# TensorE's sixteen attention heads: a loop of eight turns over two heads, or a straight program

## The chip, the core and the metric

The kernel runs on one core of a Trainium2 chip. The metric is device time in microseconds (us), the median of several runs. A core has engines with programs of their own: TensorE (PE, its weight loads shown as PEld), VectorE (DVE), ScalarE (ACT), GpSimd (POOL) and SyncE (SP, which issues the transfers here). They meet only at semaphores. Each engine's instructions are brought from memory by a transfer queue of their own, q8 in the profile.

## What is computed

A graph attention layer with 16 heads over 2048 nodes, a residual and a layer norm, then a second graph layer with a normalized adjacency, a residual and a norm:

```python
seq = (x @ W_seq).reshape(N, H, DH)                # N = 2048, H = 16, DH = 32
score1 = jnp.einsum('nhd,d->hn', seq, a1)
score2 = jnp.einsum('nhd,d->hn', seq, a2)
scores = leaky_relu(score1[:, :, None] + score2[:, None, :], 0.2)
scores = scores + (1.0 - adj)[None, :, :] * -65500.0
attn = softmax(scores, axis=-1)
hidden = jnp.einsum('hij,jhd->ihd', attn, seq).reshape(N, D_IN) @ W_out + b_out
x = layernorm(x + elu(hidden))
...
A = adj_mat((adj + adj.T) * 0.5)                   # plus identity, both sides by 1/sqrt(degree)
x = layernorm(x + (adj @ A) @ x)
```

## The kernel before, in words

Before the heads, the program projects x, turns the adjacency into `adjT` and prepares `S8`. Behind them it projects the hidden rows (L1036, L1041) and forms the two products of the second layer (L1071).

The heads are the middle stage. The exponential of a leaky ReLU has two branches, each a product of a factor of the row and a factor of the column. So a head needs no exponentials of its own: it needs a mask that says where the score is positive, and sums of values over the neighbours with and without that mask. A head on TensorE (`head` in L1001, called at L1031 and L1032) has two parts.

- The first part waits for the head's values (`vals_ok`) and for the PSUM banks to be read out (`banks_read`), and then, for each of four banks, runs a one-column matmul called `gate` (L998) that clears the bank, and 64 matmuls of the plain adjacency with 66 columns (L1012): 256 in a head.
- The second part waits for the head's masks (`masked`), runs a fifth `gate`, and then 512 matmuls of the masked adjacency (L1023 and L1025).

Each bank's last matmul counts `group_done`. That is 256 + 512 + 5 = 773 matmuls a head, each with its weight load. Everything is double buffered: the head of index 0 in a turn uses banks 0 to 3 and `vals` slot 0, the other banks 4 to 7 and slot 1.

The masks of a head are made while TensorE works on the head before. ScalarE waits for `group_done` of the head before that (`late`, L444, which also copies a part of its sums out) and makes 11 of 16 blocks by a compare (L438). VectorE makes the other five (L615) and cuts all sixteen with the adjacency (L620, which counts `masked`). Between heads VectorE also joins the sums of the finished head and makes the values of the head two places on (`finish_and_values`: L683 first, then L708, L712, L689, L717, L694, L721, L700 and L725; L717 counts `banks_read`, L700 `vals_ok`). So the values and banks that TensorE asks for at the start of a head were counted during the head before. ScalarE, VectorE and SyncE have loops of their own over two heads a turn (L485, L766, L312). SyncE loads a row of `a_rows` for a later head, 1 MB spread over all partitions (L317), when the masks made from the old row are done. The values of the first head come from GpSimd (`first_values`, L359).

Only TensorE's loop is touched, L1030 to L1032. Its waits compare semaphores with values that depend on the loop's counter `hp`.

Of the kernel before, what the change touches and what calls it, by code (L numbers as in the profile page):

```python
# [4 lines left out]
N, D, H = 2048, 512, 16  # L5
# [84 lines left out]
def build(nc, x, x_turned, adj, w_seq, a1, a2, w_out, b_out, out):  # L90
    ctx = ExitStack()
    with ctx:
# [800 lines left out]
        def _(pe):  # L893
# [107 lines left out]
            def head(heads, k, tiles):  # L1001

                slot = 1 - k
                pe.wait_ge(vals_ok, heads)
                pe.wait_ge(banks_read, heads)
                for g in range(NG):
                    bank = pb[NG * k + g]
                    gate(bank, True)
                    for i in range(IPB):
                        ib = IPB * g + i  # L1010
                        for jb in range(NB):
                            pe.matmul(bank[:, i * IW + C:i * IW + C + VC],  # L1012
                                             adjT[:, jb, ib * P:(ib + 1) * P].bitcast(fp8),
                                             vals[:, k, jb, GC:GC + VC], start=False, stop=False, skip_group_check=True)
                pe.wait_ge(masked, tiles)
                gate(pb[NG * k], False)
                for g in range(NG):
                    bank = pb[NG * k + g]
                    for i in range(IPB):
                        ib = IPB * g + i  # L1020
                        for jb in range(NB):
                            mask = masks[:, slot, jb, ib * P:(ib + 1) * P]
                            pe.matmul(bank[:, i * IW:i * IW + VC], mask.bitcast(fp8), vals[:, k, jb, 0:VC],  # L1023
                                      start=False, stop=False, skip_group_check=True)
                            last = pe.matmul(bank[:, i * IW:i * IW + VC], mask.bitcast(fp8w), vals[:, k, jb, VC:GC],  # L1025
                                             start=False, stop=(jb == NB - 1), skip_group_check=True)
                    last.then_inc(group_done, 1)

            pe.wait_ge(s_ok, 4 * NB)
            with pe.Fori(0, H // 2) as hp:  # L1030
                head(hp * 2 + 1, 0, hp * (2 * NB) + NB)  # L1031
                head(hp * 2 + 2, 1, hp * (2 * NB) + 2 * NB)  # L1032

# [93 lines left out]
```

## Time and profile before

| | before |
|---|---|
| median of 3 runs | 889.25 us (887.45 to 891.43) |
| profiled execution, its own time | 888.34 us |
| its span, first to last instruction | 886.4 us |
| instructions in the span | 31230 |
| TensorE busy | 801.0 us, 90% of the span |
| VectorE busy | 568.4 us, 64% |
| ScalarE busy | 472.3 us, 53% |
| mean granted TensorE clock | 0.949 of full speed |
| instruction queue q8 | 125 packets, 2.05 MB |

The profile shows one execution of the kernel. A granted clock of 1.00 is 2.4 GHz; TensorE has a lower level, 1.2 GHz. Idle time is put down to whatever the profile believes ended it; "issue" means that no event in the trace ended it. Matmuls overlap, so their own durations (0.19 us) are longer than the distance from one to the next.

### The profile page before, as it was taken

The page shows a single profiled execution, that of the slowest core. Times are in us where ns is not written, and L with a number is a line of the kernel's source. Part 1 is how long each engine was busy: PE and PEld are TensorE (multiplying, and loading weights), DVE is VectorE, ACT ScalarE, POOL GpSimd, SP SyncE. Part 2 cuts the span into 40 slices and gives each one's busy share as a digit, 9 for nine tenths or more (in the row PEclk, how much of TensorE's full clock was granted, in tenths as well). Part 3 has the DMA queues.
Part 4 walks back from the last instruction along what each step waited for, and adds up shares of the span by engine and source line. Part 5 has one row for each costly group of instructions (what it writes and reads, how often), then busy time and mean ns, then how long its engine had stood idle before and what let it go on. Part 6 is the DMA issues. An engine that isn't in the chain of part 4 may idle for free.

```text
span 886.4 us, 31230 instructions
## 1 busy us (share of the span) xinstructions
PE 801.0 (90%) x14291; PEld 590.6 (67%) x14291; DVE 568.4 (64%) x934; ACT 472.3 (53%) x398; POOL 104.5 (12%) x156
## 2 busy tenths in 40 slices
PE   4999988969969699698796997999998999999997
PEld 1355648969969699698796997974443444444443
DVE  3158999994994967949859599128994332244333
ACT  0568589884994858848858499014543111110010
POOL 3245662000000000000000000002330000010100
PEclk9989998979979899799797998999999999999999
DMA  8658011111011110111101100102210000000001
GB/s 290 233 181 335 14 48 51 51 51 52 7 47 52 51 51 4 51 52 50 35 21 51 51 4 4 63 27 60 60 48 0 1 1 1 0 37 37 36 36 47
DMA packets 13064, 50.80 MB, mean 57 GB/s; under 512 B 1520, under 2 KB 1520, under 8 KB 8816
## 3 DMA queue, kind: packets, MB, share of 16 engines
q1 hardware_dynamic: 12928, 48.67, 15.3%
q8 instruction: 125, 2.05, 1.0%
q14 instruction: 11, 0.09, 0.0%
HBM read 44.34 MB, written 4.33 MB: 55 GB/s over the span
## 4 chain that ended last, share of the span: by engine, by line
PE 78%; DVE 11%; issue 6%; POOL 4%; DMA 1%; ACT 0%; SPq 0%; POOLq 0%; DVEq 0%
PE pb L1071 24%; PE pb L1012 16%; PE pb L1025 14%; PE pb L1023 14%; PE pb L905 3%; PE pb L949 2%; PE pb L1041 2%; PE pb L917 1%; DVE seq L833 1%; DVE stats L808 1%; DVE rows L820 1%; DVE rows L804 1%; DVE rows L818 1%; DMA vals<-in_L_gnn_a 1%; POOL S L274 1%
## 5 line engine op out<-in xcount | busy, mean ns | idle before, releaser
L438 ACT ACTIVATE big<-rows,negb 128x2048 int8<-128x2048 f32 x177 | 336.8, 1991 | 0.0
L1025 PE MATMUL pb<-vals,big 128*128 128x66 f16 x4096 | 254.5, 193 | 0.0
L1023 PE MATMUL pb<-vals,big 128*128 128x66 f16 x4096 | 254.4, 192 | 0.0
L1025 PEld LDWEIGHTS pb<-vals,big 128*128 128x128 fp8e5 x4096 | 252.9, 96 | 0.0
L1023 PEld LDWEIGHTS pb<-vals,big 128*128 128x128 fp8e4 x4096 | 252.9, 97 | 0.0
L620 DVE TENSOR_TENSOR big<-big,adjT 128x512 uint32<-128x512 uint32 x256 | 162.4, 686 | 9.9 <-ACT big L438 9.9
L1012 PE MATMUL pb<-vals,adjT 128*128 128x66 f16 x4096 | 148.3, 203 | 16.6 <-issue 16.6
L1012 PEld LDWEIGHTS pb<-vals,adjT 128*128 128x128 fp8e4 x4096 | 145.9, 104 | 17.3 <-issue 17.3
L1071 PE MATMUL pb<-big,S 128*128 128x512 f16 x512 | 112.3, 382 | 2.6 <-ACT big L516 2.6
L1071 PE MATMUL pb<-big,adjT 128*128 128x512 f16 x512 | 110.7, 379 | 0.0
L615 DVE TENSOR_SCALAR big<-rows,negb 128x2048 uint8<-128x2048 f32 x79 | 101.2, 1283 | 0.1
L1071 PEld LDWEIGHTS pb<-big,S 128*128 128x128 fp8e4 x512 | 50.3, 98 | 64.8 <-ACT big L516 3.1
L1071 PEld LDWEIGHTS pb<-big,adjT 128*128 128x128 fp8e4 x512 | 50.1, 98 | 60.4
L905 PE MATMUL pb<-rows,seq 128*128 128x512 f32 x128 | 71.3, 648 | 9.8 <-DMA rows<-in_L_gnn_W_seq 4.3
L537 ACT ACTIVATE rows<-pb 128x512 f32<-128x512 f32 x32 | 19.0, 596 | 106.3 <-PE pb L1071 106.3
L708 DVE TENSOR_TENSOR Nm<-pb,Rl 128x528 f32<-128x528 f32 x15 | 10.6, 708 | 87.6 <-ACT Rl L444 79.2
L444 ACT ACTIVATE Rl<-pb 128x528 f32<-128x528 f32 x15 | 9.2, 611 | 107.3 <-PE pb L1025 107.3
L394 POOL TENSOR_SCALAR vals<-vals 128x512 f32<-128x512 f32 x16 | 11.2, 698 | 455.3 <-DMA vals<-in_x 454.6
L1041 PE MATMUL pb<-big,vals 128*128 128x512 f32 x128 | 58.6, 599 | 1.9 <-ACT vals L500 1.5
L516 ACT ACTIVATE big<-rows 128x512 f16<-128x512 f32 x32 | 19.9, 622 | 72.0 <-DVE rows L828 72.0
L857 DVE TENSOR_TENSOR rows<-pb,rows 128x512 f32<-128x512 f32 x16 | 11.1, 692 | 69.9 <-PE pb L1071 66.0
L998 PE MATMUL pb<-adjT 128*128 128x1 f16 x80 | 13.4, 168 | 42.8 <-DVE vals L700 28.3
(95 smaller groups left out, 691.0 us busy)
## 6 DMA issues: line engine op xcount, KB each, us to landing
big<-in_adj SPq DMA_DIRECT2D x16, 1024.0 KB, 5.5
rows<-a_rows SPq DMA_DIRECT2D x16, 1024.0 KB, 5.0
vals<-in_x SPq DMA_DIRECT2D x16, 256.0 KB, 2.6
out<-vals SPq DMA_DIRECT2D x16, 256.0 KB, 2.0
seq<-in_x_turned SPq DMA_DIRECT2D x3, 1024.0 KB, 12.6
rows<-in_L_gnn_W_seq SPq DMA_DIRECT2D x4, 256.0 KB, 4.7
big<-in_L_gnn_W_out SPq DMA_DIRECT2D x1, 1024.0 KB, 5.4
seq<-in_x_turned SPq DMA_DIRECT2D x2, 256.0 KB, 5.6
```

The source lines that it names most:

```text
L438: act.activation(masks[:, slot, t, :].bitcast(i8), rows[:, 1 - slot, :], ACT.Sign, bias=negb[:, t, bass.ds(h, 1)], scale=-1.0).then_inc(ac ...
L516: act.activation(dst, t3[:, n % 2, :], ACT.Copy, scale=LOW).then_inc(part_ok, 1)
L537: act.activation(t2[:, n % 2, :], pb[bank_of(n) + 1][:, :], ACT.Copy, scale=1.0 / LOW)\
L615: dve.tensor_scalar(masks[:, slot, t, :], rows[:, 1 - slot, :], negb[:, t, bass.ds(h, 1)], ONE8, ALU.is_gt, ALU.mult).then_inc(dve_cmp, 1)
L620: dve.tensor_tensor(m, m, adjT[:, t, :].bitcast(u32), ALU.bitwise_and).then_inc(masked, 1)
L905: last = pe.matmul(pb[b % 2][:, :], xT[:, b, k, :], W[:, k, :], start=(k == 0), stop=(k == KB - 1))
L949: last = pe.matmul(pb[4 + c][0:2 * H, :], wab[:, k, :], xT[:, 4 * c:4 * c + 4, k, :], start=(k == 0), stop=(k == KB - 1))
L1012: pe.matmul(bank[:, i * IW + C:i * IW + C + VC], adjT[:, jb, ib * P:(ib + 1) * P].bitcast(fp8), vals[:, k, jb, GC:GC + VC], start=False, s ...
L1023: pe.matmul(bank[:, i * IW:i * IW + VC], mask.bitcast(fp8), vals[:, k, jb, 0:VC], start=False, stop=False, skip_group_check=True)
L1025: last = pe.matmul(bank[:, i * IW:i * IW + VC], mask.bitcast(fp8w), vals[:, k, jb, VC:GC], start=False, stop=(jb == NB - 1), skip_group_ch ...
L1041: last = pe.matmul(pb[2 + b % 2][:, :], hT[:, b % 2, k, :], WO[:, k, :], start=(k == 0), stop=(k == KB - 1))
L1071: last = pe.matmul(pb[bank_of(n) + s][:, :], left[:, jb, b * P:(b + 1) * P].bitcast(fp8), right[:, jb, s, :], start=(jb == 0), stop=(jb == ...
```

## The change

The loop on TensorE becomes a Python loop that is written out when the program is built. TensorE's program then holds all sixteen heads one behind the other, and the wait values are constants. Nothing else is changed: the same matmuls in the same order, and the loops of the other engines stay.

```diff
             pe.wait_ge(s_ok, 4 * NB)
-            with pe.Fori(0, H // 2) as hp:
+            for hp in range(H // 2):
                 head(hp * 2 + 1, 0, hp * (2 * NB) + NB)
                 head(hp * 2 + 2, 1, hp * (2 * NB) + 2 * NB)
```

## Rows read from the trace of the kernel before

**Rows 1.** The page, part 4: chain that ended last, share of the span.

```profile
PE 78%; DVE 11%; issue 6%; POOL 4%; DMA 1%; ACT 0%; SPq 0%; POOLq 0%; DVEq 0%
```

**Rows 2.** TensorE's waits: waiting line, releaser, us in total, times, longest.

```profile
PE pb L998 <- DVE vals L700: 28.3, 5, 5.7
PE pb L1012 <- issue: 16.6, 7, 2.6
PE pb L998 <- issue: 8.4, 2, 4.9
```

**Rows 3.** Chain in order of time: start us, us, what; first return.

```profile
161.97 2.01 PE pb L1012 x64
...
185.86 0.72 issue
...
194.73 3.33 PE pb L1012 x56
198.06 2.30 PE pb L1012 x64
...
220.19 2.01 PE pb L1012 x64
```

**Rows 4.** Timeline of TensorE at returns: start us, us, instruction, [idle before <-releaser].

```profile
191.57 0.16 PE L998 MATMUL pb<-adjT 128*128 128x1 f16 x1 [5.72 <-DVE vals L700]
...
194.73 0.39 PE L1012 MATMUL pb<-vals,adjT 128*128 128x66 f16 x4 [2.52 <-issue]
...
248.92 0.16 PE L998 MATMUL pb<-adjT 128*128 128x1 f16 x1 [4.86 <-issue]
...
537.40 0.16 PE L998 MATMUL pb<-adjT 128*128 128x1 f16 x1 [3.51 <-issue]
```

**Rows 5.** Timeline of VectorE at the second and the last return.

```profile
248.84 0.41 DVE L700 TENSOR_SCALAR vals<-vals 128x1056 f16<-128x1056 f16 x1
...
538.66 0.41 DVE L700 TENSOR_SCALAR vals<-vals 128x1056 f16<-128x1056 f16 x1
```

**Rows 6.** Instruction queue, 161.97 to 185.86, to 220.19, 565.43 to 589.31: packets, MB, share.

```profile
q8 instruction: 6, 0.10, 2.0%
...
q8 instruction: 8, 0.13, 1.5%
...
q8 instruction: 6, 0.10, 1.6%
```

**Rows 7.** Chain in order of time, 589 to 592 us: end of the heads.

```profile
589.31 0.37 PE pb L1036 x3
```

**Rows 8.** Windows: stretch, length, busy us of each engine (instructions), granted clock, DMA share, GB/s.

```profile
162.00:185.80 23.80, 23.80 (x772) 23.72 (x768) 22.37 (x31) 21.43 (x12) 0.00 (x0) 1.00 0.15 52
185.80:194.70 8.90, 0.69 (x11) 0.56 (x10) 7.98 (x12) 8.82 (x6) 0.00 (x0) 0.64 0.29 113
...
207.50:214.00 6.50, 6.50 (x218) 6.50 (x214) 1.79 (x2) 0.00 (x0) 0.00 (x0) 1.00 0.42 166
```

**Rows 9.** Timeline of ScalarE and VectorE, 162 to 210 us.

```profile
162.59 20.92 ACT L438 ACTIVATE big<-rows,negb 128x2048 int8<-128x2048 f32 x11
...
183.55 0.69 DVE L620 TENSOR_TENSOR big<-big,adjT 128x512 uint32<-128x512 uint32 x1 [0.70 <-ACT big L438]
184.15 1.25 DVE L683 TENSOR_TENSOR Wt<-seq,vv 128x1056 f32 x1
...
207.34 0.69 DVE L620 TENSOR_TENSOR big<-big,adjT 128x512 uint32<-128x512 uint32 x1 [0.70 <-ACT big L438]
208.05 1.26 DVE L683 TENSOR_TENSOR Wt<-seq,vv 128x1056 f32 x1
```

**Rows 10.** Row loads: all issues of L317; then the one of 207.5 to 214.

```profile
L317 SPq DMA_DIRECT2D rows<-a_rows x14: 332/333/348, 142.3 to 498.4; - x14
...
rows<-a_rows SPq DMA_DIRECT2D x1, 1024.0 KB, 5.3
```

## The prediction

> **What bounds the kernel now.** The page comes first: TensorE holds 78% of the chain that ended last [rows 1], so what TensorE loses is lost to the kernel, if the other engines can follow. The waits view of TensorE then says where it stands still inside the sixteen heads: at the first gate of a turn (L998) and inside the first L1012 matmuls after it, never between the two heads of a turn and never at the masks [rows 2]. These are 28.3 + 8.4 + 16.6 = 53.3 us over the seven returns of the loop. The first gate of the kernel, which waits for GpSimd's values, is another wait and stays.
>
> The chain in order of time shows one return beside one change of head without a return [rows 3]. The first head of the loop ends at 161.97 and the second begins there at full pace: 64 matmuls in 2.01 us. It ends at 185.86, so a head without a return takes 23.89 us. Then the loop turns back: the first gate starts only at 191.57, eight matmuls run, and there is a second hole of 2.52 us up to 194.73 [rows 4]. The next 56 matmuls take 3.33 us and 64 more 2.30 us before the old pace is back, and the head ends at 220.19: 34.33 us after the one before, 10.44 us more than 23.89.
>
> Who ends the first hole? The view names VectorE's L700 in five returns and "issue" in two [rows 2]. That label has to be tested. In the code, the first head of a new turn waits for `vals_ok` and `banks_read` of the head two places earlier, and VectorE counted these a whole head ago. The timeline agrees: at the second return the gate starts at 248.92, while L700 starts at 248.84 and takes 0.41 us; at the last it starts at 537.40 and L700 only at 538.66 [rows 4, 5]. A gate that starts before the end of the instruction it is said to wait for does not wait for it. In the five others the events only happened to lie close.
>
> What lies in the holes is on the instruction queue q8. A head without a return is accompanied by 6 packets, in the first turn as in the last, a head behind a return by 8 [rows 6]: two fetches more, and two holes. I read this as: the jump back finds neither the page of its target nor the one after it, and TensorE waits for each in turn.
>
> **The change, part by part.** *Removed: seven jumps back.* Their price is the distance from the heads' time without returns. The heads end where L1036 takes over, at 589.31 [rows 7]. Straight, the first head ends at 161.97 as before, since its late start and slow first matmuls come from the wait for GpSimd and not from the loop. Fifteen heads of 23.89 us follow: 161.97 + 15 x 23.89 = 520.3. That is 589.3 - 520.3 = 69.0 us less, 9.9 us per return. The same sum from its pieces: 53.3 us of holes, and seven slow starts. A slow start is 0.64 us for the gate and eight matmuls (191.57 to 194.73 less the hole), 3.33 for 56 and 2.30 for 64, 6.27 us in all for what takes 2 x 2.01 us at full pace [rows 3, 4]; 7 x 2.25 = 15.7, and 53.3 + 15.7 = 69.0. The granted clock says why the start is slow: 0.64 in the stretch of the holes against 1.00 in the head before it [rows 8]. Part of that stretch and the matmuls after it had the lower level, 1.2 GHz, behind an idle TensorE. With no hole the slow start goes too.
>
> *Removed: register arithmetic of three waits a head,* which become waits on constants. I cost it at nothing: no gap stands at 161.97, where the second head of a turn makes the same waits from registers.
>
> *Added: a program eight times as long.* No row prices a page crossing in such a program by itself. From below it is 0: inside a turn a head brings about six pages with TensorE busy 23.80 of 23.80 us [rows 6, 8]. A gain is excluded, since that head has no hole to close. From above it is the second hole, 16.6 / 7 = 2.4 us and at most 2.6, in which a page was not there in time [rows 2]. I take 0, because the row nearest to the new program is the second head of the first turn: its instructions run for the first time, in sequence, just as all will. A page lasts 23.89 / 6 = 4.0 us, and the fetch hidden behind it would have to grow past that.
>
> The Trainium skill speaks against so thin a cover (Runtime: NRT & Kernel Launch, "Instruction fetch mechanics"): it says that fetching stays hidden because the sequencer needs some 20 cycles for an instruction, slower than the fill. The 773 matmuls and as many weight loads of a head would then take at least 25.8 us (estimate from that figure at 1.2 GHz, the sequencer's clock in Advanced Engine Details and Errata, "Clock Domains"), and the sum would be 849 us. The trace has 23.89 us and disagrees, so that floor gets no chance below.
>
> *What comes next once TensorE does not stop.* Each head needs its masks from ScalarE and VectorE, and both rest behind a return today. In the head without a return, ScalarE is busy for 21.43 and VectorE for 22.37 of 23.80 us [rows 8], with TensorE at full pace beside them: this is already the new regime. The chain is: head done at 161.97, eleven compares until 162.59 + 20.92 = 183.51, the last cut until 184.24, the next L683 until 185.40 [rows 9]. That is 23.4 us against a period of 23.89, and the masks, needed only after the next head's 256 L1012 matmuls (8 us), are ready 1.6 us before that head even begins. So TensorE stays the bound, with half a microsecond of room on VectorE. VectorE has its own loop, whose return is no new stall: it lies between the cut of 207.34, which takes 0.69, and L683 at 208.05 [rows 9]. The row loads that SyncE issues when masks are done come one for each head as before, a head ahead of their use.
>
> *Moved:* everything behind the heads, unchanged and 69 us earlier.
>
> The sum against the profiled execution: its own time is 888.34 us, 1.94 more than its span of 886.4; 888.34 - 69.0 = 819.3. The median of the runs shown is 0.91 us higher, so **889.25 - 69.0 = 820.2, forecast 820 us.**
>
> **The rivals.**
> *A row load delays a page.* The first hole is 3.51 us at the last return, and 5.72 us at the first [rows 4]; the last of the 14 row loads is issued at 498.4 [rows 10], so the last return meets none, and the 2.2 us of difference may be its price. If all 14 now delayed a page by that, uncovered, 14 x 2.2 = 31 us come back: 851. Against it: between 207.50 and 214.00 a whole row load passes, and TensorE is busy 6.50 of 6.50 us at a clock of 1.00 [rows 8, 10]. A few crossings may fall worse; a third of this is in my range.
> *VectorE becomes the bound.* For it speaks the room of 0.5 us. If its chain stretched to 25.0 us a head, 15 x 1.1 = 17 us come back: 837. Against: it was measured beside a TensorE that did not rest.
> *The gate really waits for the values.* Then only the holes marked issue go, 16.6 + 8.4 = 25.0 us: 864. Against: the two gates that start before L700 ends.
> *Slower: pages starve.* If a loop runs from something that keeps its pages, and a straight program has to bring each one afresh, every one of 16 x 6 = 96 crossings shows a hole. From 69.0 / 96 = 0.72 us each it is slower than before; at the second hole's 2.4 us it is 820 + 230 = 1050. Against: q8 brings 6 packets in the first turn's second head and in the last's alike [rows 6], so nothing is kept, and they are hidden.
>
> **How the numbers follow.** Forecast 0.83; row load 0.06; VectorE 0.05; values 0.03; starving 0.03. The forecast's own spread is a few us around 820: the three runs of before lie 1.8 below and 2.2 above their median. The range starts at 815 and reaches to 832, so that it takes in a third of the row loads' price and much of what VectorE could give back; 837, 851, 864 and 1050 are left out. A measurement of this kernel tells about 0.5%, 4.4 us, from no change: faster by more than that 0.96, within it 0.01, slower 0.03.
>
> **What would show it.** Right: no idle time before L998 except at the first gate, none before L1012, heads 23.9 us apart, the last one done near 520 us, clock 1.00 from the second head on, 14 packets fewer on q8, and every rest of ScalarE between two heads about 2.4 us, the 185.86 - 183.51 of the head shown. Wrong: holes of 2 us inside heads once a page (starving) or once a row load; idle time before the second gate, the one that waits for the masks (VectorE); holes of 5 us at every other first gate (values).

## The result, and the profile after

The straight program takes 830.4 us (median of 4 runs, 822.1 to 832.0) against 889.9 for the loop: a ratio of 0.9315, interval 0.9248 to 0.9381. Two later sets of runs of the same kernel gave 823.9 and 823.5. It is clearly faster, and inside the range, but about 10 us above the forecast in the profiled execution: 829.5 us, where the sum of the prediction gives 819.3. The two later medians lie some 3.5 us above the forecast.

TensorE's waits in that execution; the columns are those of [rows 2], and the waits outside the heads are left out:

```profile
PE pb L1012 <- issue: 10.4, 9, 2.4
PE pb L998 <- POOLq L388: 6.3, 1, 6.3
```

The waits of L998 for VectorE and for "issue" are gone, 36.7 us; only the first gate of the kernel still waits, for GpSimd. But L1012 has nine holes, where the loop had seven. These are not the same holes. The chain in order of time, as [rows 3] and [rows 7]:

```profile
161.54 2.01 PE pb L1012 x64
...
185.71 2.01 PE pb L1012 x64
187.72 1.92 PE pb L1012 x61
189.65 1.25 issue
...
212.99 1.76 PE pb L1012 x56
...
237.12 1.58 PE pb L1012 x50
238.70 0.98 issue
...
262.12 1.42 PE pb L1012 x45
263.54 0.69 issue
...
286.87 1.24 PE pb L1012 x39
288.10 0.99 issue
...
410.12 2.01 PE pb L1012 x64
412.13 2.01 PE pb L1012 x64
...
511.29 2.39 issue
...
532.02 0.37 PE pb L1036 x3
```

Heads follow each other without a return: the second begins at 161.54, the third at 185.71, at full pace at once. Then comes a hole in the second bank of the third head, behind 61 of its 64 matmuls; a head later a stop of a quarter of a us, which the waits view does not list, behind 56; then holes behind 50, 45, 39. The place moves forward by five or six matmuls a head, to 17 in the eleventh head. No line of the code moves like that. What does is the end of a page of instructions: a head has 2 x 773 = 1546 matmuls and weight loads, and q8 brings 97 packets between 135.4 and 532 us for sixteen heads, one for about 255 instructions. From 61 to 17 in eight heads is 5.5 matmuls a head, 11 instructions, so that six pages would hold 1546 - 11 = 1535, 256 each (an estimate from these places, and the packets agree): each head's page ends come a few matmuls earlier than the last one's. In the twelfth head, from 410.12 on, there is no hole at all, and the last one, at 511.29, is in the last head.

The heads end at 532.02 instead of 589.31. From the end of the first head that is 370.5 us, 12.1 more than 15 x 23.89 = 358.4. The nine holes are 10.4 of these; the rest lies in the same heads, which are longer than 23.9 us by 0.1 to 0.2 us more than their hole, and in the small stops of the second and fourth head. The stretch behind the heads is 1.5 us shorter (297.1 to 295.6), which no run here explains.

The instruction queue of the whole execution, from the page, and one window as [rows 8]:

```profile
q8 instruction: 112, 1.84, 0.9%
```

```profile
410.10:434.00 23.90, 23.90 (x780) 23.90 (x777) 21.78 (x30) 21.45 (x12) 0.00 (x0) 1.00 0.11 41
```

There are 13 packets fewer than the 125 of before, close to the two a return that were to go, and a head that has no hole takes 23.9 us at a clock of 1.00.

What ends the new holes? The transfer queues at the hole of 189.65, from 184 to 188 us and then from 188 to 192:

```profile
q1 hardware_dynamic: 135, 1.03, 73.1%
...
q8 instruction: 1, 0.02, 1.5%
q1 hardware_dynamic: 9, 0.02, 1.1%
```

From 184 to 188 the queue q1 moves the 1 MB of a row load and q8 nothing. The next page comes behind 188, and TensorE goes on at 190.90. In the twelfth head the page comes first, from 408.4 to 409.0, together with the first eight packets of the load:

```profile
q1 hardware_dynamic: 8, 0.07, 48.0%
q8 instruction: 1, 0.02, 14.0%
```

Read packet by packet, the trace says how late is too late. Undisturbed, one page starts on q8 about 4.0 us behind the one before. In the third head the distance is 6.7 us, and the page starts at 188.49, just when the last packet of the load ends; in the other heads with a hole up to the eleventh it is 6.0 to 7.0. In the fourth head it is 5.5, and TensorE hardly stops. So about 2 us of delay are hidden here, and no more.

So the theory to be tested: a page is asked for when the one before it is entered, 4.0 us ahead; when a row load is then in flight, it comes late and TensorE runs dry. This is the prediction's first rival, to which it gave 0.06.

### The profile page after: what moved, and what is told of

Read it like the earlier page. It is cut to its first block, busy times and chain, and to the rows that moved or that the text cites. A ratio compares the mean times of both kernels' runs of the same rounds, so it can differ in the third digit from the quotient of the medians.

```text
span 827.6 us, 31181 instructions
## 1 busy us (share of the span) xinstructions
PE 785.1 (95%) x14291; PEld 576.3 (70%) x14291; DVE 568.6 (69%) x934; ACT 472.9 (57%) x398; POOL 105.0 (13%) x156
## 4 chain that ended last, share of the span: by engine, by line
PE 81%; DVE 9%; POOL 4%; issue 4%; DMA 1%; ACT 0%; SPq 0%; POOLq 0%; DVEq 0%
PE pb L1071 25%; PE pb L1012 16%; PE pb L1025 16%; PE pb L1023 15%; PE pb L905 3%; PE pb L949 2%; PE pb L1041 2%; DVE seq L833 1%; PE pb L917 1%; DVE stats L808 1%; DVE rows L820 1%; DVE rows L804 1%; DVE rows L818 1%; DMA vals<-in_L_gnn_a 1%; POOL S L274 1%
## 5 line engine op out<-in xcount | busy, mean ns | idle before, releaser
L620 DVE TENSOR_TENSOR big<-big,adjT 128x512 uint32<-128x512 uint32 x256 | 162.6, 691 | 10.2 <-ACT big L438 10.2
L1012 PE MATMUL pb<-vals,adjT 128*128 128x66 f16 x4096 | 135.2, 196 | 10.6 <-issue 10.4
L1012 PEld LDWEIGHTS pb<-vals,adjT 128*128 128x128 fp8e4 x4096 | 132.4, 99 | 11.8 <-issue 11.8
L1041 PEld LDWEIGHTS pb<-big,vals 128*128 128x128 f32 x128 | 23.0, 190 | 26.7 <-issue 23.0
L610 DVE SCALAR_TENSOR_TENSOR S<-pb,big 128x512 fp8e4<-128x512 f32 x64 | 41.1, 683 | 0.0
L879 DVE SCALAR_TENSOR_TENSOR rows<-rows,full,seq 128x512 f32<-128x512 f32 x16 | 12.0, 747 | 41.1 <-ACT rows L537 41.1
```

The source lines that it names most:

```text
L610: dve.scalar_tensor_tensor(S8[:, r, c * CH:(c + 1) * CH].bitcast(fp8), bank[:, :], 1.0, G8[:, r, c * CH:(c + 1) * CH].bitcast(fp8), ALU.mu ...
L620: dve.tensor_tensor(m, m, adjT[:, t, :].bitcast(u32), ALU.bitwise_and).then_inc(masked, 1)
L1012: pe.matmul(bank[:, i * IW + C:i * IW + C + VC], adjT[:, jb, ib * P:(ib + 1) * P].bitcast(fp8), vals[:, k, jb, GC:GC + VC], start=False, s ...
L1041: last = pe.matmul(pb[2 + b % 2][:, :], hT[:, b % 2, k, :], WO[:, k, :], start=(k == 0), stop=(k == KB - 1))
```

## The experiments

**No row loads.** The loop's loads are taken out and only their counts stay, so heads 3 to 16 compare with old rows.

```diff
-                    sp.dma_start(rows[:, k, :], a_dram[bass.ds(h + 2, 1), :].broadcast_to((P, N)))\
-                      .then_inc(rows_in[k], 16)
+                    sp.sem_inc(rows_in[k], 16)
```

> The straight kernel without the fourteen row loads that SyncE issues inside the heads (L317); only their semaphore counts stay, so that heads 3 to 16 compare with the rows of the first two heads and their masks, and the output with them, are left wrong in value. Theory A, a page of TensorE's instructions that is asked for while a row load is in flight comes only behind it: the holes inside the L1012 matmuls of heads 2 to 11 (8 us together) go, heads are 23.9 us apart, the hole of 2.4 us in the last head stays, because the load of W_out falls there; 820 to 823 us. Theory B, a long straight program has holes of its own at some page crossings: the holes stay, 829 to 832 us.

Measured: 818.8 us (817.1 to 821.5). TensorE's waits; lines stand one higher than before, so L1011 is L1012:

```profile
PE pb L997 <- POOLq L387: 6.3, 1, 6.3
...
PE pb L1011 <- issue: 2.4, 1, 2.4
```

One hole is left, the one in the last head, and the second to the fifteenth head take 23.85 to 23.88 us each. The others came from the row loads, and theory B falls. The time, 1 us below the range expected, would not show it alone: this kernel, the next, the one with half a page more and the four turns with whole loads ran on a chip for which there is no run of the straight kernel, whose medians elsewhere are 823.5 to 830.4. What these four show, they show by where the holes stand.

**Loads in pieces.** Each row load as four loads of 32 partitions, each awaited before the next.

```diff
+        piece = sem("piece")
...
-                    sp.dma_start(rows[:, k, :], a_dram[bass.ds(h + 2, 1), :].broadcast_to((P, N)))\
-                      .then_inc(rows_in[k], 16)
+                    for q in range(4):
+                        part = slice(P // 4 * q, P // 4 * (q + 1))
+                        sp.dma_start(rows[part, k, :], a_dram[bass.ds(h + 2, 1), :].broadcast_to((P // 4, N)))\
+                          .then_inc(piece if q < 3 else rows_in[k], 16)
+                        if q < 3:
+                            sp.wait_ge(piece, hp * 96 + 48 * k + 16 * (q + 1))
```

> The straight kernel with each row load cut into four loads of 32 partitions, each issued only when the one before has landed, so that never more than a quarter of a load stands ahead of a page. Theory A: a page waits for a quarter of a load at most, about 1 us, which the 4.0 us of a page's run hide together with its own fetch of some 3 us: no holes in heads 2 to 11, 820 to 823 us. Theory B: 829 to 832 us. Theory C, what delays a page is the traffic while it lasts, whatever stands ahead of it: the loads last some 10 us instead of 4, more pages meet them, 830 us or more.

Measured: 821.2 us (819.1 to 823.5). L1012 is L1017 here:

```profile
PE pb L1017 <- issue: 2.7, 3, 2.2
```

The same bytes, spread over a longer time, cost almost nothing: 2.2 of the 2.7 us are the last head's hole. Theory C falls with B.

**The same pieces without waiting.** Four loads one behind the other, each counted on `rows_in` (which the compares then await at 64 a row). The lines show the difference from the kernel with pieces; the compares' wait values are left out.

```diff
-                          .then_inc(piece if q < 3 else rows_in[k], 16)
-                        if q < 3:
-                            sp.wait_ge(piece, hp * 96 + 48 * k + 16 * (q + 1))
+                          .then_inc(rows_in[k], 16)
```

> The straight kernel with each row load issued as four transfers of 32 partitions, but one behind the other without waiting for the one before. Theory A, a page waits for what stands ahead of it on the queues when it is asked for: the four stand there together like one load, so it is the straight kernel again, 822 to 832 us, with holes of 1 to 2.4 us in some heads. If the size of a transfer matters and not what is queued: 819 to 822 us, as with waits.

Measured: 829.0 us (825.8 to 839.1), ratio 0.9277 (0.9239 to 0.9315), against 0.9251 (0.9202 to 0.9299) for the straight kernel on the same chip. So cutting a load up gains nothing by itself; what helps comes with the waits. With them only a quarter is queued at a time, and a load takes some 11 us in place of 3 to 5; no run here separates the two.

**Half a page more ahead of the heads.**

```diff
             pe.wait_ge(s_ok, 4 * NB)
+            for _ in range(64):
+                gate(pb[0], True)
             for hp in range(H // 2):
```

> The straight kernel with 64 more gate matmuls (128 instructions, half a page) ahead of the first head, while TensorE waits for the first values anyway; nothing else moves. Theory A: every page crossing comes 2.0 us earlier against the row loads. Heads 2 to 11, whose page was asked for early in a load, now ask before it begins or when most of it is through: their holes go or fall to some tenths, and the heads behind them may get small ones; 821 to 827 us, and the holes stand in other heads than before. Theory B, with holes that belong to places of the program: the crossings move by 64 matmuls, but as many heads have a hole as before, 829 to 832 us.

Measured: 822.2 us (821.1 to 823.4). The chain's lines "issue" of more than 0.1 us inside the heads:

```profile
147.77 0.43 issue
...
286.58 0.14 issue
...
334.36 0.45 issue
...
382.36 0.97 issue
...
430.88 1.00 issue
...
507.15 0.19 issue
```

3.2 us in all, in the first, seventh, ninth, eleventh, thirteenth and last head. The third, fifth and sixth, which had holes in the profile above, have none, and where a hole is left it stands half a page away from its old place. The clearest case is the last head: its hole is 2.39 us in the profile above and 2.43 in both later ones of the straight kernel, and 0.19 here, with the same load of W_out. So 128 instructions that compute nothing moved the page ends, and the holes with them, as A expected; that they save time is not shown, since 822.2 is hardly below the straight kernel's 823.5. Three heads between the second and the eleventh still have a hole, so the rule "early in the load is late" is only roughly right.

**Twice the traffic.** Behind each row load a second transfer of 1 MB to a buffer nobody reads.

```diff
+        copies = nc.dram_tensor("copies", (H * P, N), fp32, kind="Internal").ap()
...
+                    sp.dma_start(copies[bass.ds(h * P, P), :], a_dram[bass.ds(h + 2, 1), :].broadcast_to((P, N)))\
+                      .then_inc(copied, 16)
```

> The straight kernel with a second transfer of the same size behind each row load (1 MB of copies written to a buffer in memory that nobody reads), so that the queue is occupied about twice as long, fourteen times. Theory A: a page asked for at the start of it waits up to 8 us where some 1 us is covered, so nearly every one of the 14 leaves holes of 3 to 6 us: 865 to 890 us. Theory B, holes that do not come from the transfers: 829 to 832 us.

Measured: 842.6 us (839.6 to 844.2), 19 us more than the straight kernel of the same chip (823.9). The direction is A's, the size is not. Three of the holes:

```profile
167.18 2.76 issue
...
191.40 2.19 issue
...
218.95 1.33 issue
```

Now nearly every load leaves a hole: with W_out's there are fourteen, from 0.9 to 2.8 us and 1.4 on average, little deeper than before (1.2 in the nine of the straight kernel). The transfer queues at the hole of 191.40, from 186.4 to 191.0 us and from 191.0 to 192.6:

```profile
q1 hardware_dynamic: 218, 1.65, 86.0%
...
q1 hardware_dynamic: 66, 0.43, 65.1%
q8 instruction: 1, 0.02, 3.6%
```

The page came with 0.4 MB of the traffic still to move. So a page does not wait for the end of all that is in flight, as I had assumed, but for a part of it: in the heads with a hole it starts 2.7 to 5.6 us behind the first packet of the doubled load, and 2.9 to 3.6 us behind that of a single one in the profile above. In another execution of the straight kernel a page even came in the middle of a row load without a hole. The expectation had also taken some 1 us of a wait as covered, where the profile above has about 2. When a page is asked for and what decides how long it waits (which of the 16 transfer engines carries the page, and what stands there) the traces don't show; it stays open, and with it why executions of the same kernel had between three and nine holes. The places, however, are the same in all three profiles of the straight kernel. This is the third head of the one with three holes:

```profile
185.84 1.92 PE pb L1012 x61
187.76 1.37 issue
```

**The price of a return.** A loop of four turns over four heads, once with whole loads and once with the pieces above, and the loop of eight turns with the pieces.

```diff
-            for hp in range(H // 2):
-                head(hp * 2 + 1, 0, hp * (2 * NB) + NB)
-                head(hp * 2 + 2, 1, hp * (2 * NB) + 2 * NB)
+            with pe.Fori(0, H // 4) as hp:
+                for j in range(4):
+                    head(hp * 4 + j + 1, j % 2, hp * (4 * NB) + (j + 1) * NB)
```

> A loop of four turns over four heads on TensorE, so three returns instead of seven or none. If a return costs 9.9 us each, as worked out from the loop of before: 820 + 3 x 9.9 = 850 us, plus what row loads delay inside the longer turns, 0 to 8 us, so 850 to 858 us, with 3 x 2 holes at the head of a turn (3.5 to 5.8 us before L998, 2.2 to 2.6 us in L1012). If the gain of the straight program came from something that every head pays in a loop, such as waits on registers, the time would be close to that of the loop of eight turns, 885 us or more.

> A loop of four turns over four heads on TensorE (three returns), with the row loads in four pieces, each issued when the one before has landed, so that returns are priced without the holes of whole loads. The loop of eight turns with such loads took 884.5 us and the straight program 821.2, that is 9.0 us per return: 821.2 + 3 x 9.0 = 848 us, 845 to 851. If a return of a longer turn costs another price, the time is outside of that.

> The loop of eight turns as before, with each row load cut into four loads of 32 partitions, each issued when the one before has landed. Theory A: the first hole of a return, 5.7 us where a row load stood ahead of the target's page and 3.5 us at the last return without one, falls to 3.5 to 4.5 us at all returns; six returns x 1.2 to 2.2 us make it 7 to 13 us faster than the loop with whole loads. If the length of the first hole has nothing to do with the row loads: no change within 3 us.

Measured: 858.5 us (856.5 to 862.9) with whole loads; 847.4 (846.1 to 851.4) with pieces; and the loop of eight turns with pieces 884.5 (881.0 to 886.9), a ratio of 0.9928 (0.9894 to 0.9961) to the loop with whole loads. The first return of four turns with whole loads, in TensorE's timeline:

```profile
240.25 0.16 PE L998 MATMUL pb<-adjT 128*128 128x1 f16 x1 [5.70 <-DVE vals L700]
240.27 0.62 PE L1012 MATMUL pb<-vals,adjT 128*128 128x66 f16 x8
242.86 0.39 PE L1012 MATMUL pb<-vals,adjT 128*128 128x66 f16 x4 [1.97 <-issue]
```

It is the picture of [rows 4]: two holes a return, eight matmuls apart. The time is half a us above the range expected; five more holes, 0.3 to 1.5 us, stand inside the turns, two of them at the same place, behind 58 matmuls of the second bank in the third head of a turn. With pieces, three returns cost 847.4 - 821.2 = 26.2 us, 8.7 each, and seven 884.5 - 821.2 = 63.3, 9.0 each; the three kernels ran on three chips, on which the loop of before has medians 2 us apart. The price is paid per return and hardly depends on the length of the turn. The gain of pieces in the loop, 5.6 us, is below the 7 to 13 expected, though the first holes did shorten. In that run L1003 is L998 and L1017 is L1012:

```profile
PE pb L1017 <- issue: 19.0, 11, 2.8
PE pb L1003 <- issue: 18.0, 5, 4.9
...
PE pb L1003 <- DVE vals L705: 5.6, 1, 5.6
PE pb L1003 <- DVE Nm L722: 3.6, 1, 3.6
```

First holes are 27.2 us now, 3.9 a return against (28.3 + 8.4) / 7 = 5.2 in [rows 2]. But the holes in L1012 grew from 16.6 to 19.0: four small ones came up inside the turns, all at the same place, at the start of the third bank of a turn's second head; presumably the longer traffic now reaches a page end there. And the first hole is put down to L705 once, to L722 once and to "issue" five times: a different name for the same hole, which shows how little that name is worth here.

**The last head's hole, and a better version.** Pieces as above, and W_out in four as well.

```diff
-            sp.dma_start(WO, w_out.rearrange("(k p) n -> p k n", p=P)).then_inc(wo_in, 16)
+            for k in range(KB):
+                sp.dma_start(WO[:, k, :], w_out[k * P:(k + 1) * P, :]).then_inc(wo_in, 16)
+                sp.wait_ge(wo_in, 16 * (k + 1))
...
-            pe.wait_ge(wo_in, 16)
+            pe.wait_ge(wo_in, 16 * KB)
```

> The straight kernel with row loads in four pieces as in the run before (821.2 us there), and the load of W_out, which falls into the last head, cut into four as well, each piece issued when the one before has landed. Theory A: the hole of 2.2 us in the last head goes too: 819 us, 817 to 821. If that hole belongs to the last head's place in the program: it stays and the time is 821 us.

> The straight kernel once more, unchanged, for its spread beside the kernels below: its first four runs took 829.5, 832.0, 831.3 and 822.1 us. Theory A: how many holes a run has depends on when the load of a row begins against the page crossings, which can shift by tenths of a microsecond from run to run; 820 to 832 us, mostly 829 to 832.

Measured side by side: 819.5 us (816.6 to 821.5), and 823.9 (821.5 to 835.8) for the straight kernel, which I had expected mostly at 829 to 832. Intervals overlapped, so both ran once more with more rounds on one chip.

> The straight kernel with the row loads and the load of W_out in four pieces each (819.5 us before), with more rounds beside the straight kernel on the same chip. Theory A: 817 to 821 us, below the straight kernel by 4 to 10 us and with less spread, since no run has holes left. If the spread of the straight kernel came from something else, this one spreads as much.

> The straight kernel unchanged, with more rounds, as the measure for the next kernel on the same chip: eight runs so far lie between 821.5 and 835.8 us. Theory A: the same range, by how many row loads meet a page that is being asked for; 822 to 832 us.

Measured: 817.7 us (816.4 to 818.8), ratio 0.9172 (0.9142 to 0.9203), and 823.5 (820.1 to 830.8), ratio 0.9251 (0.9202 to 0.9299). No run of the one reaches a run of the other, and the spread fell from 10.7 to 2.4 us. The chain of the version with pieces, where L1019 is L1012 and L1043 is L1036:

```profile
159.45 2.01 PE pb L1019 x64
...
518.52 0.37 PE pb L1043 x3
```

From the start of the second head to the end of the last it takes 359.1 us. The prediction's 15 x 23.89 is 358.4. The last head takes 23.88 us, without a hole.

## Why the prediction was right, and where the 10 us are

**The returns** were read rightly. The waits of L998 for L700 vanished although VectorE does the same work, so the label was wrong. The prediction's own test did not show that: the two gates that start before L700 ends are the two that the view puts down to "issue", and for the five with the label it took the run. That the gate waits for instructions fits q8 in the return of [rows 4]; from 188 to 189 us and from 192 to 193, the only pages between 185.86 and 194.73:

```profile
q8 instruction: 1, 0.02, 5.8%
...
q8 instruction: 1, 0.02, 8.6%
```

TensorE goes on behind each of them, at 191.57 and at 194.73. Packets fell by 13, the clock stayed at 1.00, and the experiments price a return at 8.7 to 9.0 us without whole row loads. With them it is 8.5 to 9.7 from the loop of eight turns and 9.4 to 11.7 from that of four, according to which median of the straight kernel (830.4 or 823.5) is taken off; the sum had 9.9.

**The period of 23.89 us**, taken from the head without a return, is what fifteen heads in a row take once nothing stands in a page's way. That floor of 20 cycles an instruction in the Trainium skill (Runtime: NRT & Kernel Launch, "Instruction fetch mechanics") would have made it 25.8 us (the prediction's estimate); the trace disagrees again, with 23.85 to 23.9 in the heads without a hole.

**ScalarE and VectorE** kept up: TensorE never waits at the gate for the masks, and ScalarE still rests 47.9 / 15 = 3.2 us on average before L444: 2.3 to 2.5 behind heads 12 to 15, which have no hole, as forecast, and 2.6 to 4.2 behind the others.

**The step that failed is "Added: a program eight times as long ... I take 0".** Its price was 10.2 us in the profiled execution (829.5 against 819.3), 12.1 in the heads less what was gained before and behind them. The measured time is in the range because a third of the row loads' price had been put into it. Of the signs of being right, "none before L1012" and "heads 23.9 us apart" failed, and holes "once a row load", a sign of being wrong, came. I read a head without a return, and one row load that passed, as what every page end would meet. They were one phase, repeated: each return starts the pages at the same place, and from the second turn on the trace has one load 17.6 to 18.8 us behind a turn's first gate, with the nearest pages some 1 us before and 3 us behind its start, a harmless moment. The other load met the return, where its price was counted as the return's. The straight program lets the page ends slide through the whole pattern. The rival "a row load delays a page" had the mechanism, with 2.2 us as its price a load; measured were 0.5 to 1.6 us in most of the heads up to the eleventh. What it lacked was the load of W_out, which leaves 2.4 us in the last head. The evidence that I set against it, a whole row load passing from 207.50 to 214.00 without a hole, was one phase of many.

## What to carry to other kernels

Price a loop's return on TensorE from two heads of the same trace, one behind a return and one not, and count in the slow clock behind the hole: here 9 to 10 us each. Test the name that a view gives a wait by whether the waiting instruction starts before the named one ends. The test says something only of the waits on which it is made; here it was made on two, and the label stood on five others. And when a program becomes straight, its instruction stream is one more transfer with a deadline, 16 KB every 4 us here: issue a large load in pieces that wait for each other, if nobody is in a hurry for it (817.7 us against 823.5 here).

## What was not expected of the hardware

Without a return, 1 MB of loads in flight could delay a 16 KB page of instructions by more than its predecessor's run of 4.0 us hides, at a cost of 0.5 to 2.4 us a time. Doubling the traffic made such delays more frequent and hardly deeper (at most 2.8 us). And 128 instructions without a purpose, put where TensorE waits anyway, moved the holes and took the last head's from 2.4 us to 0.2.
